# Two layers of routed experts: results written over their input rows, 47 row buffers, give-backs behind all dispatches

## The diff under test

`y`, the result buffers, is gone: ScalarE writes a slot's gated result into the first 128 columns of the row buffer that the slot was loaded to, and the give-back reads it there. The space makes 47 row buffers. No give-backs are left among the dispatches. The semaphores of loads and give-backs are 16 each, taken in turn, with waits that keep 16 at most under way.

```diff
-RING = 23
+RING = 47
+SIGNALS = 16
-GIVE_BACK_AMONG = (((), (), (7, 9, 11, 12, 13, 14, 15), tuple(range(16))), ((), (), (7, 9, 11, 12, 13, 14, 15), tuple(range(16))))
+GIVE_BACK_AMONG = (((), (), (), ()), ((), (), (), ()))
...
-        y = spare[:, RING * ROW:RING * (ROW + C)].rearrange("p (r n) -> p r n", n=C)
...
             def load_slot(l, s):
                 n = l * SLOTS + s
-                at = n % RING
                 if n >= RING:
-                    sp.wait_ge(returned[at], 16 * (n // RING))
+                    freed = n - RING
+                    sp.wait_ge(returned[freed % SIGNALS], 16 * (freed // SIGNALS + 1))
+                if n >= SIGNALS:
+                    sp.wait_ge(xg_turn_done, n - SIGNALS + 1)
                 row = sp.value_load(chunk_row[0:1, s:s + 1], min_val=0, max_val=SPARE_ROW + (SPARES - 1) * P)
-                sp.dma_start(xg[:, at, :], chunk_rows(l, row)).then_inc(xg_loaded[at], 16)
+                sp.dma_start(xg[:, n % RING, :], chunk_rows(l, row)).then_inc(xg_loaded[n % SIGNALS], 16)
...
                 for s in range(SLOTS):
                     n = l * SLOTS + s
                     pool.wait_ge(y_ready, n + 1)
+                    if n >= SIGNALS:
+                        pool.wait_ge(returned[n % SIGNALS], 16 * (n // SIGNALS))
                     nc.gpsimd.indirect_dma_start(result[l], bass.IndirectOffsetOnAxis(ap=xg.bitcast(I32)[:, n % RING, AIM:AIM + 1],
                                                                                       axis=0),
-                                                 y[:, n % RING, :], None).then_inc(returned[n % RING], 16)
+                                                 xg[:, n % RING, 0:C], None).then_inc(returned[n % SIGNALS], 16)
...
                         act.wait_ge(y_done, m + 1)
-                        if m >= RING:
-                            act.wait_ge(returned[m % RING], 16 * (m // RING))
-                        nc.scalar.activation(y[:, m % RING, :], bank[4 + m % 2][:, 0:C], ACT.Copy,
+                        nc.scalar.activation(xg[:, m % RING, 0:C], bank[4 + m % 2][:, 0:C], ACT.Copy,
                                              scale=xg[:, m % RING, GATE:GATE + 1]).then_inc(y_ready, 1)
```

More of the change, by code:

```diff
@@ L335, in metaformer_blocks @@
         dispatched = {(l, b): sem(f"dispatched{l}{b}") for l in range(LAYERS) for b in range(BLOCKS)}
-        xg_loaded = [sem(f"xg_loaded{r}") for r in range(RING)]
+        xg_loaded = [sem(f"xg_loaded{r}") for r in range(SIGNALS)]
         xg_turn_done = sem("xg_turn_done")
@@ L343, in metaformer_blocks @@
         y_ready = sem("y_ready")
-        returned = [sem(f"returned{r}") for r in range(RING)]
+        returned = [sem(f"returned{r}") for r in range(SIGNALS)]
         y_pair_loaded = [sem(f"y_pair_loaded{b}") for b in range(BLOCKS)]
@@ L398, in wait_returned @@
         def wait_returned(engine, l, last):
-            for at in range(RING):
-                count = sum(n % RING == at for n in range(l * SLOTS + last + 1))
+            for at in range(SIGNALS):
+                count = sum(n % SIGNALS == at for n in range(l * SLOTS + last + 1))
                 if count:
@@ L962, in turn_x @@
                     at = n % RING
-                    pe.wait_ge(xg_loaded[at], 16 * (n // RING + 1))
+                    pe.wait_ge(xg_loaded[n % SIGNALS], 16 * (n // SIGNALS + 1))
                     if s < 2 and l == 0:
```

## What the kernel has to compute

```python
# x: [16, 16, 16, 128] float32, 4096 tokens of 128 channels
x = x + attention(_ln_c(x))              # layer 0, mixer
t = tokens(x)
t = t + moe0(_ln_t(t))                   # 8 experts, top 2, gelu
x = x + whitening(_ln_c(x))              # layer 1, mixer
t = t + moe1(_ln_t(t))                   # 8 experts, top 2, silu

def moe(x):                              # either layer
    # w, idx: weights and numbers of the two best of 8 experts for each token
    for e in range(8):
        h = act(x @ W1[e])               # [tokens, 128] @ [128, 512]
        out += gate[:, e:e + 1] * (h @ W2[e])   # [tokens, 512] @ [512, 128]
```

## The kernel as it stood

| What | us |
|---|---|
| median of 3 runs | 488.26 |
| lowest, highest | 487.1, 488.27 |
| the profiled execution, its own time | 486.57 |
| its span | 484.8 |
| PE busy (share) | 397.9 (82%) |
| POOL busy (share) | 294.4 (61%) |
| DVE, ACT busy | 269.0, 231.8 |
| give-backs, L619 x142, busy; mean of one | 139.8; 0.985 |
| dispatches, L608 x128, busy; mean of one | 127.1; 0.993 |
| PE idle before L970, ended by the load of a slot's rows | 16.5 |
| granted TensorE clock, mean | 0.917 of full |

### Its profile

The page is one execution under the profiler, slowest core; times in us unless marked ns, Lnnn a source line. Parts: engine busy times, 40 slices in busy tenths (PEclk is TensorE's granted clock), DMA queues, the critical chain, the costliest instruction groups (busy, mean ns, idle before and its releaser), DMA issues.

```text
span 484.8 us, 11532 instructions
## 1 busy us (share of the span) xinstructions
PE 397.9 (82%) x3100; PEld 374.4 (77%) x3100; DVE 269.0 (55%) x1054; ACT 231.8 (48%) x507; POOL 294.4 (61%) x346
## 2 busy tenths in 40 slices
PE   4989686599999949999748478469899993999990
PEld 2677385599999949999728368468899992999990
DVE  5964958878333303336898669757833330333661
ACT  2965665474555414554464413137454551455540
POOL 7321477778777777776500006777777777777751
PEclk9999989599999979999958578879999998999996
DMA  6920012334232223475284001143333222345654
GB/s 225 343 69 0 8 50 62 99 107 103 61 100 78 69 82 109 112 232 153 76 273 119 0 2 39 51 100 95 97 88 93 74 79 66 105 115 163 240 169 141
DMA packets 40940, 51.48 MB, mean 106 GB/s; under 512 B 7888, under 2 KB 28752, under 8 KB 40752
## 3 DMA queue, kind: packets, MB, share of 16 engines
q1 hardware_dynamic: 32240, 32.90, 23.8%
q0 software_dynamic: 8640, 17.84, 10.8%
HBM read 28.79 MB, written 21.92 MB: 105 GB/s over the span
## 4 chain that ended last, share of the span: by engine, by line
PE 65%; DVE 14%; POOL 8%; DMA 5%; issue 5%; ACT 2%; SPq 1%; POOLq 0%; DVEq 0%
PE psum L983 25%; PE psum L997 24%; POOL slot_x L608 7%; PE psum L970 3%; DVE stats L1138 2%; PE psum L923 2%; DMA slot_x<-xn,slot 2%; PE psum L848 2%; PE psum L890 2%; PE psum L815 1%; PE psum L899 1%; DMA qkv<-slot_x 1%; PE psum L879 1%; DVE x_sb L1246 1%; DMA w_in<-in_L_ffn_Wg 1%
## 5 line engine op out<-in xcount | busy, mean ns | idle before, releaser
L619 POOL DMA_INDIRECT result<-qkv x142 | 139.8, 985 | 52.7 <-issue 30.8
L608 POOL DMA_INDIRECT slot_x<-xn,slot x128 | 127.1, 993 | 66.9 <-issue 33.7
L983 PE MATMUL psum<-xg_t,w_tile 128*128 128x128 f32 x1136 | 154.5, 280 | 2.1 <-DVE xg_t L1455 1.8
L997 PE MATMUL psum<-w_sb,h_t 128*128 x1136 | 152.5, 278 | 0.0
L983 PEld LDWEIGHTS psum<-xg_t,w_tile 128*128 128x128 f32 x1136 | 141.8, 196 | 3.8 <-DVE xg_t L1455 3.0
L997 PEld LDWEIGHTS psum<-w_sb,h_t 128*128 128x128 f32 x1136 | 140.1, 194 | 0.7 <-issue 0.2
L751 ACT ACTIVATE h_t<-psum 128x512 f32<-128x512 f32 x142 | 84.7, 596 | 108.8 <-PE psum L983 107.7
L1455 DVE COPY xg_t<-psum 128x128 f32<-128x128 f32 x142 | 41.2, 290 | 162.2 <-PE psum L970 154.6
L757 ACT ACTIVATE qkv<-psum,qkv 128x128 f32<-128x128 f32 x142 | 52.2, 368 | 45.4 <-PE psum L997 45.3
L1456 DVE COPY w_tile<-w_sb 128x512 f32 x142 | 61.1, 430 | 0.0
L970 PE MATMUL psum<-ident,qkv 128*128 128x128 f32 x142 | 39.4, 280 | 16.5 <-DMA qkv<-slot_x 16.5
(11 more groups left out here) (224 smaller groups left out, 433.9 us busy)
## 6 DMA issues: line engine op xcount, KB each, us to landing
qkv<-slot_x SPq DMA_DIRECT2D x142, 65.0 KB, 1.8
qkv<-result SPq DMA_DIRECT2D x16, 512.0 KB, 4.2
w_sb<-in_L_ffn_W SPq DMA_DIRECT2D x2, 2048.0 KB, 11.5
result<-qkv POOLq DMA_INDIRECT x142, 2.4
slot_x<-xn,slot POOLq DMA_INDIRECT x128, 2.4
out<-x_sb SPq DMA_DIRECT2D x8, 256.0 KB
slot_x<-empty SPq DMA_DIRECT2D x16, 65.0 KB, 1.8
x_sb<-in_x SPq DMA_DIRECT2D x1, 1024.0 KB, 8.2
```

The lines of the kernel that those rows point to most:

```text
L608: nc.gpsimd.indirect_dma_start(slot_x[l], bass.IndirectOffsetOnAxis(ap=slot[:, k, t:t + 1], axis=0), xn[:, t, :], None).then_inc(dispatche ...
L619: nc.gpsimd.indirect_dma_start(result[l], bass.IndirectOffsetOnAxis(ap=xg.bitcast(I32)[:, n % RING, AIM:AIM + 1], axis=0), y[:, n % RING, ...
L983: last = nc.tensor.matmul(bank[2 + o][:, t * P:(t + 1) * P], w1_tile[:, o, t * P:(t + 1) * P], xg_t[:, o, :], start=True, stop=True)
L997: last = nc.tensor.matmul(bank[4 + o][:, 0:C], h_t[:, o, t * P:(t + 1) * P], w2_sb[:, e, t * C:(t + 1) * C], start=t == 0, stop=t == FT - 1)
```

## On the chip

Run time went down by 1.1%.

| What | before | after |
|---|---|---|
| median, us | 487.68 (4 runs) | 482.06 (4 runs) |
| lowest, highest | 486.04, 488.27 | 480.06, 483.61 |
| ratio, 95% interval | | 0.9892 [0.9861, 0.9923] |
| the profiled execution, its own time; span | 486.57; 484.8 | 480.06; 478.3 |
| PE busy; POOL busy | 397.9; 294.4 | 397.9; 294.9 |

A forecast was written before the change was run, and what follows sets the result against it. In layer 1 GpSimd's give-backs were to last until about 466 us and TensorE to end near 467. Sum: 488.3 less 5 (layer 1) and 3 (layer 0), about 480.5 us, between 475.5 and 486.5.

The forecast's parts named there:

- The gaps before slot 41 go: TensorE's idle time before slot 41 goes as level 3 lands some 29 us earlier: about 9 us in layer 0, 11 in layer 1.
- A new stall comes at slot 60: VectorE at slot 60 waits for give-back 48's rows: about 5 us in layer 0, about 8 us in layer 1.
- Layer 0 gives about 3 us: Layer 0, after the stall of about 5 us at slot 60, gains about 3 us; VectorE's own work leads behind the slots.
- Layer 1 gives about 5 us: Layer 1: slot 60 reached near 436 us, stall of about 8 us, TensorE ends near 467 us, so about 5 us gained.
- The give-backs of layer 1 start near 376 us and last until about 466 us: GpSimd in layer 1: 32 dispatches end near 376 us, then 71 give-backs at 1.26 us last until about 466, against 473.5 before.

## Looking back

### Why the prediction held in its way, and where its sum was off

The main cause: in the kernel before, 23 give-backs stood among the dispatches of levels 2 and 3, so the rows of slot 41 came late and TensorE stood still for them, 7.0 us in layer 0 and 9.6 us in layer 1. The change issues the dispatches first: the last one of layer 0 starts at 144.2 us where it started at 172.5, the last one of layer 1 84.8 us behind the first where it was 113.1, and both gaps are gone. The two layers won 19 us by this in front of slot 42 and lost 14 us again behind slot 60, where VectorE, which works in order, stood for results that were not back. With the give-backs put back among the dispatches, but 47 buffers and results in place kept, the kernel took 488.2 us against 487.6 of the kernel before and 482.1 of the changed one: all of the gain comes from the order. The larger ring only permits it: in the new order with 23 buffers, TensorE stood 14.2 and 15.2 us at slot 23, and the kernel took 501.2 us.

Point by point:

- **The gaps before slot 41 go, about 9 and 11 us with the slow slots behind them.** Right. From the copy of slot 0 to that of slot 42 layer 0 took 81.4 us for 90.4, and layer 1, from its first dispatch to slot 42, 111.8 for 121.8: 9.1 and 10.0 us.
- **A new stall comes at slot 60, where VectorE waits for results whose give-backs now come late.** The stall came, and it takes back 14 of the 19 us. But give-back 48, the one that it hangs on, does not come late: GpSimd issued nearly without a pause up to it in both kernels, with the same number of transfers ahead of it, and it started at 206.4 us for 206.6 in layer 0, and 147.1 us behind the first dispatch for 147.2 in layer 1. It is slot 60 that came 9.6 and 10.0 us sooner and so ran into it. Slots 60 and 61 are copied 7.4 us apart in layer 0 and 8.2 in layer 1, where 1.9 is the pace: 5.5 and 6.3 us lost. Forecast were 5 and 8, so the second one was smaller than forecast. With the slow slots behind, slots 60 to 70 took 6.9 and 7.1 us longer. With the adding up begun four and five slots later this stretch was as short as before.
- **Layer 0 gives about 3 us.** Right: slot 70 was copied 2.7 us earlier, and the first dispatch of layer 1 came 3.4 us earlier.
- **Layer 1 gives about 5 us, since slot 60 is reached near 436 us and TensorE ends near 467.** This is the step that failed, in its size: it measured 3.0 us. Slot 60 came at 435.7 us in a run whose layer 1 began 3.4 us earlier, so at 439.1 on the clock of the kernel before, and TensorE ended at 466.5, so at 469.9: both 3 us later than forecast. The kernel before copied slot 40, the last ahead of its gap, at 401.4 us; 20 slots of 1.89 us further on slot 60 comes at 439.2, so 436 is between one and two slots short. How the forecast came by 436 it does not say. Its own terms spoke against the 5 us too: 11 us won less 8 and 2 lost leave 1. Measured were 10.0 won and 7.1 lost. A layer's gain is to be had from the terms and from the end time, and where the two disagree at least one of them is wrong; here both were.
- **The give-backs of layer 1 start near 376 us and last until about 466 us.** Some 3 and 6 us early: on the clock of the kernel before they start at 379.3 us, and the last one starts at 470.8 and ends at 471.8. The forecast gave each indirect DMA 1.26 us; the 32 dispatches of levels 2 and 3 took 43.6 us, where that makes 40.3, and the give-backs, from the start of the first to that of the 71st, 91.5 us, where it makes 88.2. Of these last 3.3 us 1.8 were waits for the results of the last slots; the rest was single slower issues. The 473.5 us that the forecast compares with is the end of the last give-back but one; the last ended at 474.7. So GpSimd was nearly the limit, as forecast. With the adding up begun at slots 64 and 65, and so without the stall at slot 60, TensorE's last slot came 7.0 us earlier in layer 1 and the last give-back only 1.4 us, with no wait left but the 0.3 us of each issue. And 4.1 us of idle work on GpSimd lengthened the last eight give-backs by 3.2 us there, but by 0.5 us in the kernel before.

The sum was 480.5 us, 7.8 us won; 482.1 us was measured, 5.6 won. The difference is, for the most part, the term of layer 1, 3.0 us for 5. The two traces lie further apart than the medians, 6.5 us by their spans (3.4 in layer 0, 3.0 in layer 1), since the profiled execution of the changed kernel is its fastest, 480.1 us. By the medians the later adding up brought 5.5 us more (476.6 us), by the spans of the traces 3.6: 2.2 of them up to the first dispatch of layer 1 and 1.4 in layer 1.

What stays open: of the 3.4 us by which layer 1 began earlier, 0.8 us came behind the slots of layer 0, in its whitening and what follows. Two single traces do not tell that from the spread of the runs (480.1 to 483.6 us). Nor was it tried whether fewer than 47 row buffers would carry the new order.

### What to carry to other kernels

When one engine issues two kinds of transfers in one order, moving one kind forward moves the first ones of the other kind back (the first give-back of layer 0 from 112.0 to 145.7 us), but not those behind both kinds: give-back 48 stayed where it was. The consumers that the change makes faster then run into it. So find who reads the unmoved kind first, in which slot, when that slot will now be reached, and whether that reader stands ahead of the engine that sets the pace. Work that only prepares the tail (here the adding up from slot 60 on) belongs behind the point at which its data can be there: beginning it at slots 64 and 65 gave as much again as the change itself. And where two engines have nearly the same total, 71 slots of 1.89 us behind a late start and 135 issues of about 1.3, a further gain on the one stops at the other.

### What the runs showed of the hardware

- An indirect DMA of 128 rows of 512 bytes costs GpSimd 0.96 us, and 0.30 us to the next, whether it reads a result buffer or the first 128 columns of a row buffer: median 959 ns before, 962 ns after. The Trainium skill, "Perfetto Trace Analysis", section "Summary: the profiler window per engine type", says that for a DMA of this kind the profile's span ends when its descriptors are made, and that the move of the data is not in it. The trace agrees: 0.96 us busy, and 2.3 us to landing, with the next one issued meanwhile.
- Single issues are slower at times. In the kernel with the later adding up, two from give-back 62 to 70 took 1.47 and 1.36 us in place of 0.96, 0.9 us of the 11.1 us of this stretch. The cause stays open. Loads of results alone do not explain it: the core's DMA engines were busy for a share of 0.15 to 0.23 around the first of the two (452 to 456 us) and 0.98 around the second (458 to 462 us), and with the idle work added to GpSimd three issues under a DMA share of 0.99 (458 to 462 us) took 0.96 to 1.01 us.
- TensorE's clock fell late and came back late. TensorE had its last work ahead of the stall of layer 0 by 210 us. The granted clock was 1.00 of full (2.4 GHz) up to there, 0.83 in the next 4 us, and 0.50 (1.2 GHz) from 214 to 218.5 us, when it had work again. Columns: stretch, its length, busy us and counts of PE, PEld, DVE, ACT and POOL, then the clock, DMA share and GB/s, of the kernel after:

```profile
206.00:210.00 4.00, 4.00 (x39) 4.00 (x37) 0.63 (x2) 2.01 (x5) 2.99 (x4) 1.00 0.26 64
210.00:214.00 4.00, 0.24 (x3) 0.00 (x0) 0.80 (x2) 0.37 (x1) 2.88 (x3) 0.83 0.92 327
214.00:216.00 2.00, 1.42 (x7) 1.45 (x7) 2.00 (x8) 0.00 (x0) 1.69 (x2) 0.50 1.02 416
216.00:218.50 2.50, 2.50 (x13) 2.50 (x13) 0.40 (x3) 0.72 (x2) 1.89 (x3) 0.50 0.40 149
218.50:220.00 1.50, 1.50 (x11) 1.50 (x10) 1.22 (x3) 0.27 (x2) 1.19 (x2) 0.68 0.61 96
220.00:224.00 4.00, 4.00 (x38) 4.00 (x37) 2.35 (x8) 2.14 (x5) 3.09 (x4) 1.00 0.75 293
```

A stall thus costs more than its length: 5.5 us at slot 60 and 1.4 us in the slots behind it in layer 0, 6.3 and 0.8 us in layer 1.
